# One tile of the last table's vectors fetched singly by ScalarE, SyncE's tiles shifted by one

## What was changed

Table 25 of tile 13 now comes from SyncE (as its eighth tile, where tile 14 was), and that of tile 14 from ScalarE, whose fetches go into a buffer of their own. ScalarE issues 10 of them in each phase that turns an even tile and 12 in each that turns an odd one, from tile 2 on, right behind its second "z turn", until all 128 are issued. The order of ScalarE's list behind that step is unchanged.

```diff
--- before.py
+++ after.py
@@ -51,11 +51,14 @@
 NT = BATCH // P
 
 BY_ROW = TABLES - 1
-TILES_BY_ROW = (2, 3, 5, 7, 9, 10, 12, 14, 15)
+TILES_BY_ROW = (2, 3, 5, 7, 9, 10, 12, 13, 15)
 PLACES = 4
 AT_ONCE = 32
 ROW_BYTES = 4 * D
 
+
+TILES_BY_ACT = (14,)
+ROWS_BEHIND = (10, 12)
 BETWEEN = {8: 24, 9: 24, 10: 16, 11: 16, 12: 8, 14: 8}
 
 COL_B1, COL_B2, COL_LAST = 0, M2, M2 + 1
@@ -122,7 +125,9 @@
         self.number = number
         self.half, self.pair = number % 2, number // 2
         self.by_row = number in TILES_BY_ROW
+        self.by_act = number in TILES_BY_ACT
         self.nth_by_row = sum(t < number for t in TILES_BY_ROW)
+        self.nth_by_act = sum(t < number for t in TILES_BY_ACT)
 
     def count(self, each, plus):
 
@@ -179,6 +184,7 @@
         vecs = sb("vecs", [P, GROUPS, 4, PITCH], F32)
         dots = sb("dots", [P, TABLES, PITCH], F32)
         spare = sb("spare", [P, PLACES, D], F32)
+        spare_act = sb("spare_act", [P, len(TILES_BY_ACT), D], F32)
         row_at = sb("row_at", [NT, P], I32)
         w_top0 = sb("w_top0", [P, 2, 4, TOP], F32R)
         x_all = sb("x_all", [P, BATCH], F32)
@@ -215,6 +221,7 @@
         gathered = [sem(f"gathered{u}") for u in range(NU)]
         turns = sem("turns")
         list_in, list_step = sem("list_in"), sem("list_step")
+        rows_by_act = [sem(f"rows_by_act{n}") for n in range(len(TILES_BY_ACT))]
         rows_by_sp = [sem(f"rows_by_sp{n}") for n in range(PLACES)]
         act_kept, dve_kept = sem("act_kept"), sem("dve_kept")
         x_kept = sem("x_kept")
@@ -408,7 +415,7 @@
             def gather_unit(k, u):
                 first, count = UNITS[u]
                 for f in range(first, first + count):
-                    if f == BY_ROW and k in TILES_BY_ROW:
+                    if f == BY_ROW and k in TILES_BY_ROW + TILES_BY_ACT:
                         continue
                     nc.gpsimd.indirect_dma_start(
                         out=ring[:, f, :], out_offset=None, in_=table_rows,
@@ -427,6 +434,25 @@
 
         @block.scalar
         def _(act):
+            act_numbers = [act.alloc_register(f"act_number{n}") for n in range(max(ROWS_BEHIND))]
+            fetched = [0]
+
+            def fetch_rows(count):
+
+                nth, first = divmod(fetched[0], P)
+                if nth == len(TILES_BY_ACT):
+                    return
+                if fetched[0] == 0:
+                    act.wait_ge(list_step, 4)
+                end = min(first + count, P)
+                act.load(act_numbers[0:end - first], row_at[TILES_BY_ACT[nth]:TILES_BY_ACT[nth] + 1, first:end])
+                for p, number in zip(range(first, end), act_numbers):
+                    at = bass.RuntimeValue.of_register_unchecked(
+                        number, min_val=0, max_val=(TABLES * ROWS - 1) * ROW_BYTES)
+                    nc.scalar.dma_start(spare_act[p:p + 1, nth, :].bitcast(mybir.dt.uint8),
+                                        table_bytes[0:1, bass.ds(at, ROW_BYTES)]).then_inc(rows_by_act[nth], 16)
+                fetched[0] += end - first
+
             for c in range(3):
                 nc.scalar.dma_start(staged[32 * c:32 * c + 32, 0, 0:BOT1], bot_w0).then_inc(raw_in[0], 16)
             act.wait_ge(const_made, 3)
@@ -510,6 +536,8 @@
                     elif kind == "z turn":
                         act.wait_ge(zt_filled, i.count(2, n[0] + 1))
                         nc.scalar.activation(z0_of(n[0], 0), zt_in(n[0]), ACT.Copy).then_inc(zt_high, 1)
+                    if (kind, *n) == ("z turn", 1) and k is not None and i.number > 0:
+                        fetch_rows(ROWS_BEHIND[k.half])
 
             for part, steps in OPENING:
                 if part == "bottom":
@@ -518,6 +546,7 @@
                     phase(steps, Tile(1), Tile(0))
             for n in range(2, NT):
                 phase(PHASE_15 if n == NT - 1 else PHASE, Tile(n), Tile(n - 1))
+            assert fetched[0] == P * len(TILES_BY_ACT)
             phase(LAST, None, Tile(NT - 1))
 
             def send_probs(q, h, first, end):
@@ -745,13 +774,17 @@
                 if not (k.number == 0 and u < 2):
                     pe.wait_ge(dve_kept if n % 2 else act_kept, k.turned(n))
                 first, count = UNITS[u]
-                by_row = k.by_row and u == NU - 1
-                lacking = k.nth_by_row + k.by_row if u == NU - 1 else 0
+                by_row, by_act = k.by_row and u == NU - 1, k.by_act and u == NU - 1
+                lacking = k.nth_by_row + k.by_row + k.nth_by_act + k.by_act if u == NU - 1 else 0
                 pe.wait_ge(gathered[u], k.count(16 * count, 16 * (count - lacking)))
                 if by_row:
                     pe.wait_ge(rows_by_sp[k.nth_by_row % PLACES], 16 * P * (k.nth_by_row // PLACES + 1))
+                if by_act:
+                    pe.wait_ge(rows_by_act[k.nth_by_act], 16 * P)
                 for c in range(count):
                     row_of = ring[:, first + c, :]
+                    if by_act and first + c == BY_ROW:
+                        row_of = spare_act[:, k.nth_by_act, :]
                     if by_row and first + c == BY_ROW:
                         row_of = spare[:, k.nth_by_row % PLACES, :]
                     last = nc.tensor.transpose(turned[n % 2][:, c, :], row_of, ident[:, :])
```

## What the kernel has to compute

```python
x = relu(relu(relu(dense_x @ bot_w0.T + bot_b0) @ bot_w1.T + bot_b1) @ bot_w2.T + bot_b2)
ly = vmap(lambda W, idx: W[idx])(emb_W, lS_i)          # 26 tables, 2048 samples, 128 floats each
T = concatenate([x[:, None, :], transpose(ly, (1, 0, 2))], axis=1)
Z = einsum('bid,bjd->bij', T, T)
R = concatenate([x, Z[:, _LI, _LJ]], axis=1)           # 128 + 351 values
z = relu(R @ top_w0.T + top_b0)
z = relu(z @ top_w1.T + top_b1)
p = sigmoid(z @ top_w2.T + top_b2)
```

## Baseline

| | before |
|---|---|
| time, median of 3 runs | 554.03 us (553.59 to 554.55) |
| the profiled execution, its own time | 554.61 us |
| its span | 553.0 us |
| TensorE matmuls busy | 519.1 us (94%) |
| GpSimd busy | 387.6 us (70%), and 120.2 us between its gathers put down to "issue" |
| VectorE busy | 271.0 us (49%) |
| ScalarE busy | 229.3 us (41%) |
| granted TensorE clock, mean | 0.992 of full speed |
| gathers (L413) / single fetches by SyncE (L344) | 407 / 1152 |

### Its profile

How to read it: one execution, slowest core, us unless ns; L and a number is a source line. 1 busy time by engine, 2 the same in 40 slices (tenths; PEclk the granted TensorE clock), 3 DMA queues, 4 the chain that set the end, 5 groups by cost and what they waited for, 6 DMA issues and landing times.

```text
span 553.0 us, 10621 instructions
## 1 busy us (share of the span) xinstructions
PE 519.1 (94%) x3216; PEld 442.6 (80%) x3216; DVE 271.0 (49%) x588; ACT 229.3 (41%) x505; POOL 387.6 (70%) x414
## 2 busy tenths in 40 slices
PE   3999789999999999999999989999998999989997
PEld 2788669898989888787888878798887879788886
DVE  7888765354444444353434435344443535344342
ACT  4477545353433524252533424352432425334242
POOL 6777777777777777777777777777777777777100
PEclk9999899999999999999999999999999999989999
DMA  7675743333333333333333333333333333333100
GB/s 160 168 203 132 212 86 55 54 56 55 56 53 57 55 53 56 55 56 54 56 54 55 55 56 56 53 56 55 55 54 57 54 55 55 56 53 53 21 0 2
DMA packets 21192, 37.18 MB, mean 67 GB/s; under 512 B 10912, under 2 KB 12320, under 8 KB 21136
## 3 DMA queue, kind: packets, MB, share of 16 engines
q0 software_dynamic: 13024, 26.70, 30.3%
q1 hardware_dynamic: 7872, 9.61, 6.0%
q10 hardware_dynamic: 240, 0.20, 0.1%
HBM read 36.46 MB, written 0.01 MB: 66 GB/s over the span
## 4 chain that ended last, share of the span: by engine, by line
PE 48%; POOL 31%; issue 12%; DVE 3%; ACT 3%; DMA 3%; DVEq 0%; ACTq 0%
POOL ring L413 31%; PE banks L879 14%; PE banks L823 12%; PE banks L739 6%; PE banks L859 5%; PE turned L757 4%; PE banks L832 3%; DMA ring<-tables,rows 2%; PE banks L841 1%; PE banks L889 1%; PE turned L859 1%; PE banks L798 1%; ACT z_rows L509 1%; ACT z L512 1%; ACT w_top L438 1%
## 5 line engine op out<-in xcount | busy, mean ns | idle before, releaser
L413 POOL DMA_INDIRECT ring<-tables,rows x407 | 386.4, 949 | 126.2 <-issue 120.2
L879 PE MATMUL banks<-w_top,z 128*128 128x512 f32 x744 | 191.5, 403 | 3.0 <-ACT z L512 1.0
L879 PEld LDWEIGHTS banks<-w_top,z 128*128 128x128 f32 x744 | 134.8, 190 | 31.8 <-ACT z L512 5.7
L823 PEld LDWEIGHTS banks<-vecs 128*123 128x123 f32 x1024 | 114.4, 188 | 2.9 <-ACT vecs L444 1.3
L823 PE MATMUL banks<-vecs 128*123 128x104 f32 x1024 | 115.3, 271 | 1.1 <-ACT vecs L444 1.1
L686 DVE COPY dots<-banks 32x208 f32<-32x208 f32 (+1 forms) x128 | 67.7, 529 | 71.7 <-PE banks L823 70.5
L444 ACT ACTIVATE vecs<-turned 128x512 f32<-128x512 f32 (+1 forms) x56 | 56.8, 1014 | 110.5 <-PE turned L757 110.3
L493 ACT ACTIVATE dots<-banks 32x208 f32<-32x208 f32 x128 | 67.9, 530 | 72.5 <-PE banks L823 71.7
L604 DVE COPY vecs<-turned 128x512 f32<-128x512 f32 (+1 forms) x56 | 55.9, 998 | 51.1 <-PE turned L757 50.8
L757 PE MATMUL turned<-ident,ring 128*128 128x128 f32 x407 | 62.9, 275 | 13.3 <-DMA ring<-tables,rows 10.1
L757 PEld LDWEIGHTS turned<-ident,ring 128*128 128x128 f32 x407 | 48.7, 142 | 24.4 <-issue 18.6
(11 more groups left out here) (81 smaller groups left out, 359.7 us busy)
## 6 DMA issues: line engine op xcount, KB each, us to landing
spare<-tables SPq DMA_DIRECT2D x1152, 0.5 KB
ring<-tables,rows POOLq DMA_INDIRECT x407, 3.3
staged<-top_w SPq DMA_DIRECT2D x12, 512.0 KB, 4.0
staged<-bot_w SPq DMA_DIRECT2D x1, 512.0 KB
b_rows<-top_b SPq DMA_DIRECT2D x1, 512.0 KB
w_rows<-top_w SPq DMA_DIRECT2D x1, 512.0 KB
staged<-dense SPq DMA_DIRECT2D x6, 64.0 KB, 2.3
staged<-dense SPq DMA_DIRECT2D x3, 128.0 KB, 4.0
```

The source lines that it names most:

```text
L413: nc.gpsimd.indirect_dma_start(out=ring[:, f, :], out_offset=None, in_=table_rows, in_offset=bass.IndirectOffsetOnAxis(ap=rows[:, k, f:f + ...
L823: last = nc.tensor.matmul(dot_banks[n][0:DOT_ROWS, g // 4, g % 4 * P:g % 4 * P + 4 * TABLES], group.rearrange("p q f -> p (q f)")[:, 0:DOT ...
L879: last = nc.tensor.matmul(C[:, c, :], z0[:, zs, k, :], w_top1[:, k, ws, outputs(c)], start=at == 0, stop=at == len(products) - 1)
```

## Expected

The prediction took GpSimd's gathers to set the pace, then TensorE from 486 us on. One gather of 1.25 us off 554.03 us gave 552.8 us; it predicted 552.9 us, range 551.7 to 554.4.

## Measured

About level: a run takes 0.34% less time than it did.

| | before | after |
|---|---|---|
| time, median of 7 runs each, taken in turn | 554.55 us (553.59 to 555.41) | 551.76 us (551.34 to 553.58) |
| ratio, 95% interval | 1 | 0.9966 (0.9951 to 0.998) |
| the profiled execution, its own time | 554.61 us | 553.58 us |
| its span | 553.0 us | 551.9 us |
| gathers / single fetches by SyncE / by ScalarE | 407 / 1152 / 0 | 406 / 1152 / 128 |

The kernel is faster by 0.34%, which is 1.9 us of 554.55 by the ratio; the two medians lie 2.8 us apart.

A forecast was written before the change was run, and what follows sets the result against it.

The forecast's parts named there:

- The main cause: GpSimd's gathers set the pace; without table 25 of tile 13, its issues from tile 14 on start 1.25 us earlier.
- The gain is carried whole to the end: From tile 14 to the kernel's end: the 1.25 us saved stays whole, 554.03 - 1.25 = 552.8 us.
- From 486 us TensorE works without waiting: After tile 14's last turns, TensorE sets the time without waits, so the 1.25 us reaches the end.
- The sum: Whole kernel: one gather of 1.25 us off 554.03 us gives 552.8 us, a gain of 0.23%.
- The reading of tile 13's last turns: TensorE waits 0.18 us before tile 13's last turns; its last turn comes somewhat sooner without a 26th gather.
- tile 14's 1.76 us of waiting: TensorE's waits in tile 14's last turns, 1.14 + 0.62 us, let it follow gathers that come 1.25 us earlier.
- ScalarE's groups: ScalarE's 10 or 12 fetches a tile take 4.0 or 4.8 us at 0.40 us each; a small overrun costs nothing.
- its 4.31 us of idle time: ScalarE's idle time ahead of an even tile's turn 4, set against a fetch group of 4.0 or 4.8 us.
- The way to the slower side: Shared fetch path delays SyncE's tile 13 by 36 us, end near 590 us; slower by over 0.2% had chance 0.11.

## Afterwards

### Why the prediction held, and where it missed

**The main cause, as forecast: one gather less on the engine that sets the pace.** GpSimd starts a gather every 1.25 us, and TensorE waits for the last ones of each tile from tile 6 on. With the gather of tile 13's table 25 left out and nothing put in its place, the kernel took 552.29 us against 554.14 (ratio 0.9965, 0.9953 to 0.9978), as the whole change did beside it (552.15 us, 0.9964). With tile 8's left out it took 552.40 us against 553.79 (0.9977, 0.9966 to 0.9988). In the traces GpSimd's starts jump forward at the missing gather by 1.26 us, by 1.25 us for tile 8's and in a second traced execution of the change, and by 1.11 us in the first, where the gather just ahead took 1.09 us in place of 0.94.

**"The gain is carried whole to the end", 1.25 us: the way is right, the term is small beside the measured middle.** The measured gain is 1.9 us by the ratio. The range of 551.7 to 554.4 us holds the 551.76 us, just. 1.25 us of 554 is a ratio of 0.9977, which lies inside the intervals of three of the four comparisons with one gather less and at the edge of the fourth (0.9951 to 0.9977), so no single comparison shows or excludes 0.7 us more. Together they lean towards more: the 13 executions with tile 13's gather gone that were measured beside the same 24 of the kernel before (7 with only the gather left out, 6 of the whole change) took 552.25 us in the mean against 554.10, a gain of 1.85 us, with 1.5 to 2.2 us as an estimate from the scatter of these times. With tile 8's gather left out the means were 552.70 and 553.88 us, a gain of 1.2 us. Nothing points to ScalarE or SyncE for the rest: the gather alone has the gain of the whole change, and ScalarE's fetches added to the kernel before gave 0.9992 (0.9981 to 1.0002). A stretch of TensorE at the lower clock behind 486 us, seen in the profiled executions of before and of before with ScalarE's fetches added, and in none of the others, costs 1.1 us. But with that idle time of TensorE filled by extra transposes, the kernel stayed at 0.9999 (0.9989 to 1.0009), so sparing this wait is not what gains. The clock over whole executions stays a candidate. Of the 24 executions of the kernel before, the nine with a mean granted clock of 0.991 or less took 554.4 us in the mean, the five with 0.996 or more 553.5 us; and the clock was 0.997 in the mean of the 13 executions of the change against 0.993 in those 24. But with only tile 13's gather left out the gain was as large at a mean clock of 0.995. Where the rest comes from, if there is a rest, stays open.

**"From 486 us TensorE works without waiting": this step was wrong.** It was read from an execution in which TensorE had lost 1.1 us to the lower clock and so arrived late at the last gathers. In all six traces without that slow stretch TensorE waits 0.2 to 0.4 us at turn 5 of tile 15 (tables 20 to 23). The sum didn't suffer, since tile 15's gathers had moved forward as well. A gather taken away behind that turn (table 24 of tile 15) brought nothing: 554.11 against 554.14 us. The reading of tile 13's last turns was short as well: it named a wait of 0.18 us there, and the kernel before waits 1.11 us more ahead of the very last one. That changed nothing in the sum, as tile 14's 1.76 us of waiting had room for the 1.25 us.

**ScalarE's groups: no cost, but mis-sized.** The prediction took SyncE's 0.40 us for each fetch of ScalarE, so 4.0 us for a group of ten and 4.8 us for twelve. A fetch takes 0.34 us (3.39 us for ten) to 0.37 us (4.41 us for twelve). But the time ahead of the first one, where the group's register load lies, was left out. From the end of the activation before to the first fetch 1.5 to 1.9 us pass in six of the twelve groups, 0.7 us in three, and in the other three the fetches begin before the activation ends; why they differ isn't shown. With 1.9 us ahead, ten keep ScalarE for 5.32 us, over its 4.31 us of idle time, and with 1.5 us twelve keep it for 5.98 us. In tile 12 turn 4's copy came 1.1 us later, and turn 6, the first to need it, started 2.9 us after its end, as argued: slack behind the group, not the size of the hole, made it free.

**The way to the slower side didn't happen.** It was that both engines' fetches share one path and SyncE's tile 13 comes 36 us late. SyncE's 1056 fetches took 419.18 us before and after, and 419.21 us with ScalarE's fetches added to the kernel before. The Trainium skill says in "DMA: Bandwidth & Descriptors", section "Issuing engines are not separate DMA queues", that starting DMAs from several engines saves only the time their sequencers take to start them, as all run on the same 16 DMA engines. By this rule what a second issuer can add here is issuing time, and the trace agrees: what is short is the 0.40 us that SyncE takes per fetch, which it keeps beside ScalarE's fetches, while SyncE's queue takes 5.9% of the 16 DMA engines' time in the page of after and GpSimd's 30.7%.

### What to carry to other kernels

Where one engine issues at a fixed interval and another waits for it at the end of each stage, an issue taken away anywhere ahead of the last wait is worth its interval to the end (1.25 us here), and one behind the last wait nothing that shows. When a group of small issues is put into an idle gap, count what is ahead of the first issue too, and look for the slack behind the gap. Before pricing 1 us from a pair of traces, compare the pacing engine's start times item by item: here the traced pair had its 1.1 us from the clock, and the gather showed only in further executions.

### What the runs showed of the hardware

Single executions wander by as much as the effect. GpSimd's first 38 us put it anywhere from 0.45 us early to 0.39 us late against before, and three executions fell behind by another 0.4 to 0.9 us until tile 13. Part of that came in single steps, as the 1.09 us beside the usual 0.94 us in the last line here (timeline of after). The larger part came in hundredths: from tile 4 to tile 13 their gathers started 1.251 us apart in the mean and those of before 1.249 us, which makes 0.5 us in 253 gathers.

```profile
448.49 0.94 POOL L420 DMA_INDIRECT ring<-tables,rows  x1 [0.31 <-issue]
449.74 0.94 POOL L420 DMA_INDIRECT ring<-tables,rows  x1 [0.30 <-issue]
450.99 1.09 POOL L420 DMA_INDIRECT ring<-tables,rows  x1 [0.31 <-issue]
```

TensorE's granted clock fell to half for some 4 us at different tiles in different executions, from tile 7 on always at a tile's last turns or directly behind them, where TensorE had waited 1.7 to 2.0 us in two pieces; most such waits had no fall behind them. Seven of the eight traces also have one such stretch between 58 and 64 us. The Trainium skill says in "TensorE: Matmul & The Clock Gate", section "What's actually happening", that the clock has only the two levels 1.2 and 2.4 GHz; the windows wholly inside a stretch agree with 0.50. Such a stretch cost 1.1 us behind 486 us, and nothing at 420 us, where the next wait for a gather took it up.
